# Residual convolutions and attention on 8 cores: every first convolution of image 1 by F(4,3), weights ahead at the head, new orders of work

## The chip, the cores and the metric

The kernel runs on the 8 cores of one Trainium2 chip, each with its own two of 16 images; the cores do not talk to each other. The time is the device time of one launch in microseconds, that of the slowest core.

## What is computed

The input is (16, 64, 64, 64) in float32: image, channel, row, column. First come three residual steps with two 3x3 convolutions each, then a linear attention with two 1x1 convolutions:

```python
for _ in range(3):
    t = relu(conv(x, w1) + b1)
    x = x + (1/3) * (conv(t, w2) + b2)
x = relu(x)
q, k, v = split(einsum(qkv_w, x))          # 8 heads of 8 channels
k = ln(k) * kln_w + kln_b;  v = ln(v) * vln_w + vln_b      # mean and std over a head's 8 channels
kv = einsum('bhnd,bhne->bhde', k, v) / N   # sum over all 4096 pixels
ret = einsum('bhnd,bhde->bhne', q, kv) + x
u = gelu(einsum(o1_w, ret));  u = einsum(o2_w, u) + x
return gelu(u)
```

## The kernel before

**Layout.** The 128 partitions are 64 channels of the even columns and 64 of the odd ones, so a row of an image is 32 slots (33 with the border). Each 3x3 convolution is then three row taps times two slots of 128x128 weights.

**Two ways to convolve.** A *direct* convolution (`direct`, L827; step name `conv.s.i.c`: step s, image i, chunk c) takes a chunk of 13 rows (the last one 12): x and the weights are each split into a high part (made by ScalarE, `x_high`, L464) and a low part (made by VectorE, `x_low`, L775), and 18 products of 430 columns, three passes of six, go into one bank of PSUM. ScalarE evicts it with the relu (`relu_t`, L474). The very first chunk (L815) is done in float32 with the raw weights.

An *F(4,3)* convolution works on half an image. VectorE makes six planes from the rows (`spread`, L643 to L659), TensorE multiplies each by its own transformed weights in float32 (`prod.k.s.i.h.p`: convolution k, step s, image i, half h, pair of planes p; four products, L848), ScalarE evicts the pairs (`drain`, L491 to L500), and VectorE makes four rows out of six planes (`merge`, L677 to L690, and `ends`, L699). For a first convolution (k = 0) ScalarE then applies the relu (`relu_z`, L508), for a second one (k = 1) VectorE adds the result to x (`update`, L708). GpSimd writes the border columns after each relu (L444, L445).

All second convolutions are done by F(4,3), and of the first ones those that `WINOGRAD` lists, (step, image): before the change steps 0 and 1 of image 1. Step 2 of image 1 and all steps of image 0 are direct.

**Attention.** For each chunk of 16 rows: `relu_x` (ScalarE, L513), `project` (TensorE, L877: k and v), `squares` (ScalarE, L523, L529), `deviation` (VectorE, L713), `root` (ScalarE, L536, L539), `normalise` (VectorE, L724 to L729), `outer` (TensorE, L890: k by v, summed over all four chunks). Then `fold` and `fold_out` turn kv, q and o1 into one matrix per image, and per chunk follow `up` (L922), `gelu` (L545), `down` (L931), `add` (L795) and `finish` (L549) and the store.

**What sets the order.** Three lists written out by hand, `PE_ORDER`, `ACT_ORDER` and `DVE_ORDER`, give each engine its queue; an engine runs its list in order and waits on semaphores counted from the lists. The places of the convolutions in four banks of PSUM and in the tiles for planes, products and results are worked out from these lists too. The loads are issued at the start by SP (x and the second weights) and ScalarE (the first weights), and SP issues the stores. Five products of zeros at TensorE's start (L855) only keep it busy.

Of the kernel before, what the change touches and what calls it, by code (L numbers as in the profile page):

```python
# [78 lines left out]

PE_ORDER = steps_of("""  # L80
    conv.0.0.0 conv.0.0.2 conv.0.0.1 prod.0.0.1.1.0 prod.0.0.1.1.1 prod.0.0.1.1.2 prod.0.0.1.0.1 prod.0.0.1.0.0
    prod.0.0.1.0.2 conv.0.0.3 prod.1.0.0.0.0 prod.1.0.0.0.1 conv.0.0.4 prod.1.0.0.0.2 prod.1.0.1.0.1
    prod.1.0.1.0.2 prod.1.0.1.0.0 prod.1.0.0.1.0 prod.1.0.0.1.2 prod.1.0.0.1.1 prod.1.0.1.1.1 prod.1.0.1.1.2
    prod.1.0.1.1.0 conv.1.0.0 conv.1.0.1 conv.1.0.2 conv.1.0.4 prod.0.1.1.1.0 prod.0.1.1.1.2 prod.0.1.1.0.0
    prod.0.1.1.0.1 prod.0.1.1.0.2 prod.0.1.1.1.1 conv.1.0.3 prod.1.1.0.0.1 prod.1.1.0.0.0 prod.1.1.0.0.2
    prod.1.1.0.1.0 prod.1.1.0.1.2 prod.1.1.1.1.1 prod.1.1.1.1.2 prod.1.1.1.1.0 prod.1.1.1.0.2 prod.1.1.1.0.1
    prod.1.1.0.1.1 conv.2.0.0 conv.2.0.1 prod.1.1.1.0.0 conv.2.0.2 conv.2.0.4 conv.2.0.3 prod.1.2.0.0.2
    prod.1.2.0.0.1 prod.1.2.0.0.0 prod.1.2.0.1.0 conv.2.1.4 prod.1.2.0.1.1 prod.1.2.0.1.2 project.0.0
    project.0.1 conv.2.1.1 project.0.2 project.0.3 conv.2.1.0 outer.0.1 outer.0.0 conv.2.1.2 outer.0.3
    outer.0.2 conv.2.1.3 prod.1.2.1.0.0 prod.1.2.1.0.1 prod.1.2.1.0.2 prod.1.2.1.1.1 prod.1.2.1.1.0 fold.0.0  # L90
    prod.1.2.1.1.2 project.1.0 project.1.1 fold.0.1 fold.0.2 project.1.3 fold.0.3 project.1.2 outer.1.0 up.0.0
    up.0.1 outer.1.1 outer.1.3 down.0.1 outer.1.2 down.0.0 fold.1.0 up.0.3 up.0.2 fold.1.1 down.0.3 fold.1.2
    down.0.2 fold.1.3 up.1.0 up.1.1 up.1.2 down.1.0 up.1.3 down.1.1 down.1.2 down.1.3
""")
ACT_ORDER = steps_of("""
    w1_high x_high.0.0.0 x_high.0.0.1 x_high.0.0.2 x_high.0.0.3 relu_t.0.0.0 relu_t.0.0.2 relu_t.0.0.1
# [892 lines left out]
```

## Time and profile before

| | |
|---|---|
| median of 3 runs | 215.06 us (214.02 to 229.27) |
| the profiled execution's own time | 214.19 us |
| its span on the slowest core | 212.4 us (all cores: 207.4 to 212.4) |
| TensorE products busy | 197.7 us (93%) |
| TensorE weight loads busy | 163.4 us (77%) |
| VectorE busy | 176.8 us (83%) |
| ScalarE busy | 93.7 us (44%) |
| POOL busy | 10.4 us (5%) |
| loads | first weights 385 KB, second weights 672 KB, x in 8 chunks of 264 KB |

PE is TensorE, PEld its weight loads, DVE VectorE, ACT ScalarE, POOL GpSimd. The profile is of one execution, on the slowest of the cores. A stretch of an engine's busy time can hold overlapping instructions, since one starts before the last one has ended; the price of a step is then read from its start to the next one's start. PEclk is TensorE's granted clock as a share of full speed (2.4 GHz). A float32 product shows as two instructions in the trace, and as one in the code. "Chain of waits" is the chain of work that ended last, followed back from the last instruction.

### The profile page before, as it was taken

Reading aid. Unit: us, or ns where it says so; the run is one execution under the profiler, and the core shown is the slowest. Engines: PE = TensorE matmul, PEld = TensorE weight load, DVE = VectorE, ACT = ScalarE, POOL = GpSimd, SP = SyncE. Lnnn points to the kernel's source line nnn. Section 1 sums busy time; section 2 is a strip of 40 time slices with the busy share of each in tenths; the row PEclk is TensorE's granted clock in tenths of the full one; section 3 lists DMA queues with packets and bytes.
Section 4 is the critical chain, followed back from the end, with each engine's and each line's share of the span. In section 5 each row is a group of like instructions: output and inputs, shape, how many; then the busy total and the mean of one; then the engine's idle time right before and its main releaser. Section 6 shows DMA issues by size and latency. Waiting matters only on the chain.

```text
span 212.4 us, 3001 instructions; the slowest of 8 cores (207.4 to 212.4 us)
## 1 busy us (share of the span) xinstructions
PE 197.7 (93%) x1052; PEld 163.4 (77%) x1052; DVE 176.8 (83%) x348; ACT 93.7 (44%) x160; POOL 10.4 (5%) x84
## 2 busy tenths in 40 slices
PE   7699999999996999999999999999999996869892
PEld 6269889988895998888889899898889884834330
DVE  0599999999999995989979999969696899983423
ACT  2421334434523023454352443448971349992453
POOL 7000000100000000010000000000000000000000
PEclk9999999999999799999999999999999999696999
DMA  5960000000000000000000000000000000001215
GB/s 123 260 230 0 0 5 0 0 0 0 3 0 2 0 2 3 0 0 0 0 0 3 0 0 3 2 0 0 3 0 0 3 2 0 3 0 49 99 49 197
DMA packets 2606, 5.52 MB, mean 26 GB/s; under 512 B 288, under 2 KB 288, under 8 KB 2592
## 3 DMA queue, kind: packets, MB, share of 16 engines
q1 hardware_dynamic: 2448, 4.95, 7.4%
q10 hardware_dynamic: 144, 0.39, 0.7%
q8 instruction: 8, 0.13, 0.3%
q14 instruction: 6, 0.05, 0.1%
HBM read 3.25 MB, written 2.10 MB: 25 GB/s over the span
## 4 chain that ended last, share of the span: by engine, by line
PE 56%; DVE 16%; ACT 8%; issue 4%; DVEq 0%
PE ps L848 25%; PE ps L827 19%; PE ps L931 4%; PE ps L877 3%; PE ps L922 3%; ACT squares L529 3%; DVE m L679 2%; PE ps L890 2%; DVE sums L677 2%; DVE z L699 1%; ACT kv_more L523 1%; DVE xs L708 1%; DVE z L689 1%; DVE z L690 1%; DVE ahead L643 1%
## 5 line engine op out<-in xcount | busy, mean ns | idle before, releaser
L848 PE MATMUL ps<-planes,w_planes 128*128 128x256 f32 (+1 forms) x384 | 85.7, 380 | 0.0
L848 PEld LDWEIGHTS ps<-planes,w_planes 128*128 128x128 f32 x384 | 71.9, 188 | 11.5
L474 ACT ACTIVATE ts<-ps,first_w 128x429 f32<-128x429 f32 (+1 forms) x20 | 12.2, 611 | 45.4 <-PE ps L827 42.8
L827 PE MATMUL ps<-x_high,w_high 128*128 128x430 f32 (+1 forms) x114 | 27.6, 379 | 2.2 <-DVE x_low L775 2.0
L827 PE MATMUL ps<-x_low,w_high 128*128 128x430 f32 (+1 forms) x114 | 25.7, 362 | 0.0
L827 PEld LDWEIGHTS ps<-x_high,w_high 128*128 128x128 f32 x114 | 21.3, 193 | 5.2 <-issue 3.4
L827 PE MATMUL ps<-x_high,w_low 128*128 128x430 f32 (+1 forms) x114 | 25.1, 355 | 0.0
L827 PEld LDWEIGHTS ps<-x_low,w_high 128*128 128x128 f32 x114 | 22.1, 195 | 0.8
L827 PEld LDWEIGHTS ps<-x_high,w_low 128*128 128x128 f32 x114 | 21.3, 188 | 0.7
L500 ACT ACTIVATE m<-ps 128x512 f32<-128x512 f32 x24 | 14.2, 593 | 16.9 <-PE ps L848 16.9
L646 DVE TENSOR_TENSOR stepped<-ts 128x1056 f32<-128x1056 f32 x12 | 15.0, 1250 | 0.0
L708 DVE TENSOR_TENSOR xs<-xs,z 128x1024 f32<-128x1024 f32 x12 | 14.6, 1221 | 0.2
L677 DVE TENSOR_TENSOR sums<-m 128x512 f32<-128x512 f32 (+1 forms) x16 | 11.0, 689 | 4.3 <-ACT m L491 2.5
L491 ACT ACTIVATE m<-ps 128x528 f32<-128x528 f32 x12 | 7.3, 610 | 14.4 <-PE ps L848 14.4
L795 DVE TENSOR_TENSOR x_stage<-ps,x_stage 128x512 f32<-128x512 f32 x8 | 5.5, 691 | 9.8 <-PE ps L931 9.8
L464 ACT ACTIVATE x_high<-xs 128x528 fp32r<-128x528 f32 x16 | 9.8, 639 | 5.3 <-DVE xs L708 5.0
L775 DVE TENSOR_TENSOR x_low<-xs,x_high 128x528 fp32r<-128x528 f32 x16 | 11.1, 702 | 1.0 <-ACT x_high L464 1.0
L877 PE MATMUL ps<-kvw,x_stage 64*128 64x112 f32 x128 | 10.0, 310 | 2.0 <-ACT x_stage L513 2.0
L699 DVE TENSOR_TENSOR z<-z,m 128x512 f32<-128x512 f32 (+1 forms) x16 | 11.0, 691 | 0.8
L877 PEld LDWEIGHTS ps<-kvw,x_stage 64*128 64x128 f32 x128 | 9.2, 216 | 3.1 <-issue 3.1
L679 DVE SCALAR_TENSOR_TENSOR m<-m,sums 128x512 f32<-128x512 f32 (+1 forms) x16 | 11.1, 696 | 0.6
L659 DVE SCALAR_TENSOR_TENSOR planes<-stepped 128x528 f32<-128x528 f32 x16 | 11.2, 700 | 0.0
(118 smaller groups left out, 228.6 us busy)
## 6 DMA issues: line engine op xcount, KB each, us to landing
xs<-in_x SPq DMA_DIRECT2D x8, 264.0 KB, 8.6
out<-x_stage SPq DMA_DIRECT2D x8, 256.0 KB, 2.0
rest_w<-in_rest_in SPq DMA_DIRECT2D x1, 672.0 KB, 9.1
first_w<-in_first_in ACTq DMA_DIRECT2D x1, 385.0 KB, 6.9
```

Source lines behind the costliest of these rows:

```text
L474: nc.scalar.activation(ts[i][:, 1 + first:1 + end, :].rearrange("p r s -> p (r s)"), ps[:, CONV_BANK["conv", s, i, c], 0:(end - first) * P ...
L500: main = nc.scalar.activation(to, taken, ACT.Copy)
L646: vec.tensor_tensor(stepped.rearrange("p c r w -> p (c r w)"), flat[:, 2 * PITCH:(2 + HALF_ROWS) * PITCH], flat[:, 0:HALF_ROWS * PITCH], A ...
L659: vec.scalar_tensor_tensor(to[:, :, 4:6], stepped[:, :, 0:2], -4.0, stepped[:, :, 2:4], ALU.mult, ALU.add).then_inc(planes_made, 1)
L677: vec.tensor_tensor(both, pluses, minuses, ALU.add).then_inc(summed, 1)
L679: vec.scalar_tensor_tensor(minuses, minuses, -2.0, both, ALU.mult, ALU.add).then_inc(summed, 1)
L699: vec.tensor_tensor(rows, rows, m[M_TILE[stage]][:, 4:6, 0:width], ALU.add).then_inc(z_ended, 1)
L708: vec.tensor_tensor(rows, rows, new, ALU.add).then_inc(x_updated, 1)
L775: vec.tensor_tensor(whole_rows(x_part[1][i], c), whole_rows(xs[i], c), whole_rows(x_part[0][i], c), ALU.subtract).then_inc(x_ready, 1)
L827: last = mm(ps[:, CONV_BANK[step], 0:count], w1_part[w][:, r, slot, :], x_part[x][i][:, at:at + count], start=n == 0, stop=n == len(terms) ...
L848: last = mm(to, w_planes[k][:, plane, P * slot:P * (slot + 1)], tile[:, :, at:at + width], start=slot == 0, stop=slot == 1)
L877: last = mm(ps[:, bank + q, FREE * n:FREE * (n + 1)], pixels[half, P * n:P * (n + 1)], kvw[half].rearrange("p t h d -> p (t h d)"), start= ...
```

## The change

`WINOGRAD` gets (2, 1): the first convolution of image 1 is by F(4,3) in all three steps. All three lists are laid anew; the whole diff of them would tell a reader little, so of PE_ORDER stand here its lines around the third step.

```diff
-WARM_PRODUCTS, WARM_COLUMNS = 5, 256
+WARM_PRODUCTS, WARM_COLUMNS = 4, 256
...
-WINOGRAD = ((0, 1), (1, 1))
+WINOGRAD = ((0, 1), (1, 1), (2, 1))
...
 PE_ORDER = steps_of("""
...
-    prod.1.1.0.1.1 conv.2.0.0 conv.2.0.1 prod.1.1.1.0.0 conv.2.0.2 conv.2.0.4 conv.2.0.3 prod.1.2.0.0.2
-    prod.1.2.0.0.1 prod.1.2.0.0.0 prod.1.2.0.1.0 conv.2.1.4 prod.1.2.0.1.1 prod.1.2.0.1.2 project.0.0
-    project.0.1 conv.2.1.1 project.0.2 project.0.3 conv.2.1.0 outer.0.1 outer.0.0 conv.2.1.2 outer.0.3
+    prod.1.1.1.1.0 prod.1.1.1.0.1 prod.1.1.1.0.0 prod.1.1.1.0.2 conv.2.0.1 conv.2.0.0 conv.2.0.2 conv.2.0.3
+    conv.2.0.4 prod.0.2.1.0.1 prod.0.2.1.0.0 prod.0.2.1.0.2 prod.0.2.1.1.0 prod.0.2.1.1.1 prod.1.2.0.0.1
+    prod.1.2.0.0.0 prod.1.2.0.0.2 prod.0.2.1.1.2 prod.1.2.0.1.1 prod.1.2.0.1.2 prod.1.2.0.1.0 warm.9.63
...
+        def load_x(engine, i, c):
+            engine.dma_start(whole_rows(xs[i], c), x[:, i, C1_ROWS * c:C1_ROWS * (c + 1), :].rearrange(
+                "p r s -> p (r s)")).then_inc(x_in[i][c], 16)
...
         def _(sp):
+            sp.dma_start(first_w[:, :], first_in).then_inc(first_weights, 16)
             for i in range(OWN):
                 for c in range(C1_CHUNKS):
-                    sp.dma_start(whole_rows(xs[i], c), x[:, i, C1_ROWS * c:C1_ROWS * (c + 1), :].rearrange(
-                        "p r s -> p (r s)")).then_inc(x_in[i][c], 16)
-                if i == 0:
-                    sp.dma_start(rest_w[:, :], rest_in).then_inc(rest_weights, 16)
+                    if (i, c) != (0, 0):
+                        load_x(sp, i, c)
+            sp.dma_start(rest_w[:, :], rest_in).then_inc(rest_weights, 16)
...
         def _(act):
-            act.dma_start(first_w[:, :], first_in).then_inc(first_weights, 16)
+
+            load_x(act, 0, 0)
...
+                if kind == "warm":
+
+
+                    closed = any(name[0] == "fold" for name in PE_ORDER[:PE_ORDER.index(step)])
+                    bank = SMALL_BANK[0] if closed else SMALL_BANK[1]
+                    for _n in range(step[1]):
+                        mm(ps[:, bank, BANK - CH:], w1_raw[:, 0, 0:P], w1_raw[:, 0, 0:CH],
+                           start=True, stop=True)
```

The filler steps (`warm.n.m`) are n products of 64 columns into columns of a bank that nobody reads: 5 behind the first chunk, 16 ahead of step 1 and 9 ahead of image 1's last second convolution. They wait for nothing.

**The head, SP's queue.** `first_w` are the first weights, `xs` the chunks of x, `rest_w` the second weights. Before:

```order
## SP: 6 rows
0 L384 UNCONDITIONAL_BRANCH
1 L388 DMA xs<-in_x 128x528 x4
2 L391 DMA rest_w<-in_rest_in 128x1344
3 L388 DMA xs<-in_x 128x528 x4
4 L396 DMA out<-x_stage 128x512 x8
```

and now:

```order
## SP: 6 rows
0 L391 UNCONDITIONAL_BRANCH
1 L393 DMA first_w<-in_first_in 128x770
2 L386 DMA xs<-in_x 128x528 x7
3 L398 DMA rest_w<-in_rest_in 128x1344
4 L403 DMA out<-x_stage 128x512 x8
```

The first weights lead SP's queue, the second weights have gone behind all of x, and chunk 0 of image 0 has gone to ScalarE's queue, where the first weights were.

**The third step on TensorE**, from the last direct convolution of image 0 to attention. Before, image 1's direct chunks (six products each pass, three passes a chunk) lay among the projections (L877) and the outer products (L890) of image 0:

```order
60 L877 MATMUL ps<-kvw,x_stage 128x112 x16
61 L827 MATMUL ps<-x_high,w_high 128x430 x6
62 L827 MATMUL ps<-x_low,w_high 128x430 x6
63 L827 MATMUL ps<-x_high,w_low 128x430 x6
64 L890 MATMUL ps<-ts 64x64 x16
65 L827 MATMUL ps<-x_high,w_high 128x430 x6
66 L827 MATMUL ps<-x_low,w_high 128x430 x6
67 L827 MATMUL ps<-x_high,w_low 128x430 x6
68 L890 MATMUL ps<-kv_more 64x64 x16
```

and now (L856 is the F(4,3) product, 264 columns wide in a first convolution, L873 the filler, L893 the projection, L906 the outer product):

```order
53 L856 MATMUL ps<-planes,w_planes 128x264 x20
54 L856 MATMUL ps<-planes,w_planes 128x256 x12
55 L856 MATMUL ps<-planes,w_planes 128x264 x4
56 L856 MATMUL ps<-planes,w_planes 128x256 x12
57 L873 MATMUL ps<-first_w 128x64 x9
58 L856 MATMUL ps<-planes,w_planes 128x256 x8
59 L893 MATMUL ps<-kvw,x_stage 128x112 x16
60 L856 MATMUL ps<-planes,w_planes 128x256 x16
61 L893 MATMUL ps<-kvw,x_stage 128x112 x24
62 L906 MATMUL ps<-kv_more 64x64 x8
```

No direct chunk of image 1 is left; image 0's outer products have gone behind every convolution.

**The end of the convolutions on VectorE.** An update of x is the `xs<-xs,z` row, a sum of squares the `TENSOR_REDUCE`; a normalisation is a product, a reciprocal and a product. Before, behind the last update of image 0 (digits behind a name are the image or the tile):

```order
261 L708 TENSOR_TENSOR xs0<-xs0,z1 128x4x8x32
262 L713 TENSOR_REDUCE std0<-squares1 128x128
263 L713 TENSOR_REDUCE std0<-squares0 128x128
264 L724 TENSOR_TENSOR scale0<-ts0 128x64
265 L726 RECIPROCAL scale0<-scale0 128x64
266 L729 TENSOR_TENSOR ts0<-ts0,scale0 128x8x64
267 L724 TENSOR_TENSOR scale0<-ts0 128x64
```

and now, behind the last updates of image 1:

```order
316 L716 TENSOR_TENSOR xs1<-xs1,z0 128x4x8x32
317 L707 TENSOR_TENSOR z1<-z1,m1 128x2x256
318 L721 TENSOR_REDUCE std0<-squares1 128x128
319 L716 TENSOR_TENSOR xs1<-xs1,z1 128x4x8x32
320 L721 TENSOR_REDUCE std0<-squares0 128x128
321 L732 TENSOR_TENSOR scale0<-kv_more0 128x64
322 L734 RECIPROCAL scale0<-scale0 128x64
323 L737 TENSOR_TENSOR kv_more0<-kv_more0,scale0 128x8x64
```

Before, all four sums and normalisations of image 0 stood ahead of image 1's last spreads; now three of the sums stand ahead of the last update and the rest behind it.

## Rows read from the trace of the kernel before

**Rows 1.** Cores: span and mean granted clock of TensorE, two of eight.

```profile
core 0: 212.4 us, clock 0.975
core 1: 207.6 us, clock 0.984
```

**Rows 2.** Timeline, VectorE, core 0, then core 1: start, duration, instruction.

```profile
7.78 0.43 DVE L574 TENSOR_TENSOR sums<-first_w 128x256 f32<-128x256 f32 x1 [6.57 <-DMA first_w<-in_first_in]
...
5.30 0.42 DVE L574 TENSOR_TENSOR sums<-first_w 128x256 f32<-128x256 f32 x1 [4.09 <-DMA first_w<-in_first_in]
```

**Rows 3.** Busy us (x instructions) by stretch: PE, PEld, DVE, ACT, POOL; PEclk, DMA share, GB/s.

```profile
2.00:5.30 3.30, 3.30 (x10) 2.55 (x8) 0.00 (x0) 0.52 (x1) 2.76 (x19) 1.00 0.88 195
68.50:143.90 75.40, 75.22 (x356) 67.31 (x356) 68.59 (x123) 27.91 (x50) 2.68 (x22) 0.98 0.00 1
...
179.90:190.90 11.00, 7.75 (x87) 6.04 (x87) 10.44 (x20) 10.11 (x18) 0.00 (x0) 0.84 0.01 1
190.90:200.00 9.10, 9.10 (x35) 3.62 (x36) 2.92 (x9) 3.32 (x6) 0.00 (x0) 0.81 0.15 58
```

**Rows 4.** Waits of the whole span: us in total, times, longest us.

```profile
DVE ahead L643 <- POOL ts L445: 3.0, 3, 1.7
...
DVE sums L677 <- ACT m L491: 2.5, 1, 2.5
...
PE ps L827 <- DVE x_low L775: 2.0, 1, 2.0
...
DVE scale L724 <- ACT ts L539: 1.8, 1, 1.8
...
DVE sums L677 <- ACT m L500: 1.7, 1, 1.7
...
DVE x_low L775 <- ACT x_high L464: 1.0, 2, 0.7
```

**Rows 5.** Timeline of VectorE: start us, us, instruction, [idle before].

```profile
74.78 0.71 DVE L643 SCALAR_TENSOR_TENSOR ahead<-xs 128x528 f32<-128x528 f32 x1
...
78.68 0.71 DVE L643 SCALAR_TENSOR_TENSOR ahead<-ts 128x528 f32<-128x528 f32 x1
...
85.04 0.71 DVE L677 TENSOR_TENSOR sums<-m 128x528 f32<-128x528 f32 x1 [2.49 <-ACT m L491]
...
87.97 0.71 DVE L699 TENSOR_TENSOR z<-z,m 128x528 f32<-128x528 f32 x1
88.67 0.71 DVE L677 TENSOR_TENSOR sums<-m 128x528 f32<-128x528 f32 x1
...
135.22 1.32 DVE L775 TENSOR_TENSOR x_low<-xs,x_high 128x528 fp32r<-128x528 f32 x2
...
147.70 2.07 DVE L713 TENSOR_REDUCE std<-squares 128x128 f32<-128x896 f32 x2
...
178.65 1.21 DVE L708 TENSOR_TENSOR xs<-xs,z 128x1024 f32<-128x1024 f32 x1
...
187.81 0.26 DVE L724 TENSOR_TENSOR scale<-kv_more 128x64 f32<-128x64 f32 x1
...
189.30 0.27 DVE L724 TENSOR_TENSOR scale<-kv_more 128x64 f32<-128x64 f32 x1
```

**Rows 6.** Chain of waits: start us, us, blocks of products (x instructions).

```profile
77.10 10.88 PE ps L848 x48
...
91.56 19.03 PE ps L848 x88
...
119.74 10.51 PE ps L827 x54
```

**Rows 7.** Chain of waits at the end, same columns.

```profile
193.13 2.01 PE ps L931 x2
...
201.08 3.00 PE ps L922 x6
...
207.53 1.11 PE ps L931 x2
```

More of the change, by code:

```diff
@@ L80 @@
 PE_ORDER = steps_of("""
[L81 to L85, printed above, removed]
@@ L94 @@
+    down.0.0 outer.1.3 down.0.1 fold.1.0 up.0.2 fold.1.1 up.0.3 fold.1.2 down.0.2 fold.1.3 down.0.3 up.1.0
+    up.1.1 down.1.0 up.1.2 down.1.1 up.1.3 down.1.2 down.1.3
 """)
 ACT_ORDER = steps_of("""
[L96 to L98 removed]
@@ L109 @@
[L109 to L112 removed]
+    x_high.0.0.0 x_high.0.0.1 x_high.0.0.2 w1_high x_high.0.0.3 relu_t.0.0.1 relu_t.0.0.2 relu_t.0.0.0
@@ L113 @@
+    finish.0.1 gelu.1.0 gelu.1.1 finish.0.2 gelu.1.2 finish.0.3 gelu.1.3 finish.1.1 finish.1.0 finish.1.2
+    finish.1.3
 """)
 DVE_ORDER = steps_of("""
-    w1_planes x_low.0.0.0 w1_low x_low.0.0.2 x_low.0.0.1 w2_planes x_low.0.0.3 spread.0.0.1.1 spread.0.0.1.0
-    spread.1.0.0.0 merge.0.0.1.1 merge.0.0.1.0 ends.0.0.1.1 ends.0.0.1.0 rest spread.1.0.1.0 merge.1.0.0.0
-    spread.1.0.0.1 ends.1.0.0.0 spread.1.0.1.1 update.0.0.0 merge.1.0.0.1 x_low.1.0.0 ends.1.0.0.1
-    merge.1.0.1.0 x_low.1.0.1 ends.1.0.1.0 update.0.0.1 update.0.1.0 merge.1.0.1.1 x_low.1.0.2 ends.1.0.1.1
@@ L129 @@
-    add.0.2 fold_out.1.4 add.1.0 add.1.1 add.1.2 add.1.3
+    w1_planes x_low.0.0.1 x_low.0.0.0 w1_low x_low.0.0.2 x_low.0.0.3 spread.0.0.1.0 spread.0.0.1.1 rest
+    w2_planes spread.1.0.0.0 merge.0.0.1.1 merge.0.0.1.0 ends.0.0.1.1 ends.0.0.1.0 spread.1.0.0.1
+    spread.1.0.1.1 spread.1.0.1.0 merge.1.0.0.0 merge.1.0.0.1 ends.1.0.0.0 ends.1.0.0.1 update.0.0.0
+    update.0.0.1 x_low.1.0.0 merge.1.0.1.1 x_low.1.0.1 merge.1.0.1.0 x_low.1.0.2 ends.1.0.1.1 ends.1.0.1.0
+    update.0.1.1 update.0.1.0 x_low.1.0.3 spread.0.1.1.0 spread.0.1.1.1 spread.1.1.0.0 merge.0.1.1.0
@@ new lines @@
+    spread.1.1.0.1 ends.0.1.1.0 merge.0.1.1.1 ends.0.1.1.1 merge.1.1.0.0 spread.1.1.1.1 ends.1.1.0.0
+    spread.1.1.1.0 update.1.0.0 merge.1.1.0.1 x_low.2.0.0 ends.1.1.0.1 x_low.2.0.1 update.1.0.1 merge.1.1.1.0
+    merge.1.1.1.1 x_low.2.0.2 ends.1.1.1.0 ends.1.1.1.1 update.1.1.0 update.1.1.1 x_low.2.0.3 spread.0.2.1.0
+    spread.0.2.1.1 spread.1.2.0.0 merge.0.2.1.0 spread.1.2.0.1 ends.0.2.1.0 merge.0.2.1.1 merge.1.2.0.0
+    ends.0.2.1.1 ends.1.2.0.0 update.2.0.0 spread.1.2.1.1 merge.1.2.0.1 spread.1.2.1.0 ends.1.2.0.1
@@ new lines @@
+    deviation.0.1 update.2.0.1 merge.1.2.1.1 deviation.0.0 ends.1.2.1.1 merge.1.2.1.0 update.2.1.1 ends.1.2.1.0
+    deviation.0.3 update.2.1.0 deviation.0.2 normalise.0.3 normalise.0.0 normalise.0.2 normalise.0.1
+    deviation.1.0 fold_out.0.0 deviation.1.1 fold_out.0.1 normalise.1.0 fold_out.0.2 deviation.1.2 fold_out.0.3
+    deviation.1.3 fold_out.0.4 normalise.1.1 normalise.1.2 normalise.1.3 add.0.0 fold_out.1.0 add.0.1
+    fold_out.1.1 fold_out.1.2 fold_out.1.3 fold_out.1.4 add.0.2 add.0.3 add.1.0 add.1.1 add.1.2 add.1.3
```

57 lines of the change are left out of this document (25 added, 32 removed).

## The prediction, made before the changed kernel ran

> **What bounds the kernel now.** I read the spans of the cores first, then the busy time by stretch, then who waited for whom, then the chain of waits, and last the timeline of VectorE for the price of each step. The slowest core ends at 212.4 us and core 1 at 207.6 [rows 1]. Part of that difference is there at the start: VectorE gets the first weights at 7.78 us on core 0 and at 5.30 on core 1 [rows 2].
>
> From 68.5 to 143.9 us TensorE is busy for 75.22 of 75.40 us, and the chain of waits runs through its blocks alone; VectorE is busy for 68.59 there [rows 3]. Before 68.5 the chain is VectorE's. So this is no kernel with one bound. From the first weights (7.78) to the end of the last update of x (178.65 + 1.21 = 179.9) VectorE has 172.1 us, and its idle times in it are five groups, 2.5 + 3.0 + 1.7 + 1.8 + 1.0 = 10.0 us [rows 4, 5]. It works for 162.1 us of 172.1. A change that takes work from TensorE and gives work to VectorE can win at most those 10.0 us less what it gives.
>
> **The change on TensorE.** It removes one direct convolution, five chunks of 18 products. Three chunks of 18 (one of them short) take 10.51 us, so five take 17.5. It adds 6 pairs of planes, which as one image's first convolution take 10.88 us [rows 6]. That saves 6.6 us. Of a step (after the change all three are alike) TensorE then has 17.5 + 10.9 and twelve pairs of the second convolutions at 19.03 / 11 = 1.73, 20.8 us: together 49.2. The 30 filler products stand where TensorE would wait; each group can delay the next convolution only if that is ready by then, and I take nothing for them.
>
> **The change on VectorE.** A spread takes 3.90 us from its first instruction to the next one's (74.78 to 78.68), a merge 2.93 (85.04 to 87.97), the ends 0.70 (87.97 to 88.67), a low part of x 0.66 (two in 1.32) [rows 5]. Added are two of each of the first three, 15.1 us; removed are four low parts, 2.6. Net +12.5 us. This is more than the 10.0 us that VectorE had idle: **VectorE is the bound after the change**. Of a step it has six spreads, six merges, six ends, four updates of 1.13 and four low parts: 23.4 + 17.6 + 4.2 + 4.5 + 2.6 = 52.3 us against TensorE's 49.2, and those are per step near the same, which matters below.
>
> ScalarE gets six evictions and two relus of z for five relus and four high parts of x. It is busy for 27.91 of 75.40 us in the fullest convolution stretch [rows 3], so this costs nothing unless its queue order delays something. POOL's borders get fewer.
>
> **The move of image 0's attention.** Before the last update VectorE now does the four sums of squares (1.03 each, 2.07 for two) and four normalisations (1.49 each, 187.81 to 189.30) of image 0 and three small evictions [rows 5]: 4.1 + 6.0 + 0.6 = 10.7 us. In the new order only three of the sums stand ahead of it, 3.1. So 7.6 us go behind the last update. VectorE's work from the weights to the last update is 162.1 + 12.5 - 7.6 = 167.0 us.
>
> **The head.** Now the weights (385 KB, ACT's queue) share the engines with the first chunks on SP's. After the change only one chunk (264 KB) can be ahead of or beside them. From 2.0 to 5.3 us the queues moved 195 GB/s [rows 3], 644 KB, which is the 649 KB of both. So the weights land near 5.3; core 1 has them then even now. The gain is bounded by 5.0 and 7.8 (no gain, if a single late engine was the cause); I take 5.6, nearest to the sum of bytes. The other chunks and the second weights come behind. The DMA has carried 3.25 MB by some 14 us now, and VectorE asks for the second weights only after three low parts and two spreads more than before, so I cost that at nothing.
>
> The Trainium skill (DMA: Bandwidth & Descriptors, Issuing engines are not separate DMA queues) says that DMAs of SP and ACT run on the same 16 engines and interleave. By that rule the swap of queues is worth nothing by itself and only the bytes ahead count; had the weights a share of their own, 385 KB at 195 GB/s would have landed near 4.0. The trace agrees with the rule: alone on their queue they still took until 7.78 on core 0 [rows 2].
>
> **Waits that stay.** By following the new orders with these durations I find VectorE waiting 1.3 us at its first merge (TensorE's fifth pair of image 1 comes late) and 0.5 at the last ones; I take 2.2 in all. The bounds are 0 and the 10.0 us of now [rows 4]; the low end is nearer because TensorE has 3 us less than VectorE in each step. The last update then ends at 5.6 + 167.0 + 2.2 = 174.8 us, 5.1 sooner than now.
>
> **The tail.** Now VectorE's last normalisation ends 11.0 us behind the last update, at 190.9. After the change one more sum, four more normalisations and three evictions are in that stretch: 11.0 + 1.0 + 6.0 + 0.6 = 18.6. It ends at 193.4, **2.5 us later than now**. Here the gain is given back.
>
> Behind it TensorE now needs 21.5 us to the end of the span. A 512-column product takes 0.945 us (eight from 201.08 to 207.53 + 1.11), and 3.8 us lie between the last one and the end [rows 7]. After the change there remain, in TensorE's order, one outer product (0.6), five such products of image 0 (4.7), four folds (1.0), eight products of image 1 (7.6) and the 3.8: 17.7 us. Near 193 one product took 2.01 us instead of 0.945 [rows 7], where the mean granted clock was 0.81 [rows 3]; I expect one such loss, 1.1. So 193.4 + 17.7 + 1.1 = 212.2 us for the slowest core, against 212.4. The profiled execution's time is 214.19, 1.8 over its span. Forecast: **214.0 us**. The median of the runs shown, 215.06, is 0.9 above that execution, within their scatter.
>
> **The rivals.** A 2% difference, 4.3 us, is about what a measurement of this kernel can tell from no change.
>
> *The floor is reached.* VectorE never waits, the weights land at 5.0 and the tail keeps its clock: 5.0 + 167.0 + 18.6 + 17.7 = 208.3, 210.1 us. For it speaks that TensorE has less in each step; against it, that VectorE's idle times now are mostly for a chain through ScalarE and POOL [rows 4], which get no shorter.
>
> *VectorE's waits stay, and the kernel is slower.* A step's chain (update, high part, low part, convolution, relu, border, spread, product, eviction, merge) passes through both engines, and they are within 3.1 us of each other. TensorE lost 2.0 us waiting for a low part near 68 us [rows 4], and its mean clock from 68.5 to 143.9 is 0.98, some 1.5 us more. If TensorE loses more than about 3 us in a step, the third step's first products of image 1 come late and VectorE waits at its merges. With 10.0 us of waits as now, the time is 214.0 + 7.8 = 221.8.
>
> *A cold tail.* From the last convolution products to the first 512-column ones TensorE has only attention's short products, spread over some 20 us. Now that stretch, 11 us long, already has a mean clock of 0.84 [rows 3]. If the clock is at its lower level (1.2 GHz) for the outer products and all of image 0's products, five of them pay 0.945 more, less the 1.1 counted: 214.0 + 3.6 = 217.6. The Trainium skill (TensorE: Matmul & The Clock Gate, What's actually happening) has the throttled state as the default and activity as what releases it. By that rule this is the case to expect if those groups are too thin, and the third filler, placed ahead of them, wouldn't help.
>
> *The head does not change.* If the 7.78 us come from a straggling DMA engine rather than from the bytes ahead, VectorE starts as now: 216.2.
>
> **How the numbers follow.** Forecast 0.50; floor 0.12; waits stay 0.17; cold tail 0.13; head unchanged 0.08. Faster by over 2% needs 210.8 or less against the median: a good half of the floor's chance and little else, 0.08. Slower needs over 219.4: nearly all of the waits' chance, 0.15. Within 2%: 0.77. The range is 210.2 to 219.0: it takes in half of the floor's case, the cold tail and the unchanged head, and leaves out most of the waits' case.
>
> **What would show it.** Weights on VectorE at about 5.6 us on core 0. VectorE busy for about 189 us (176.8 + 12.5), its idle groups between the weights and the last update some 2 us. The last update at 174.8, the last normalisation at 193.4, the two being 18.6 apart. TensorE with gaps in the third step where now it is full. The spans of the cores closer to each other, since what sets them is then the same work of VectorE. The prediction is wrong if VectorE's idle time in the convolutions is over 5 us, if the last update comes before 172, or if 512-column products take 1.9 us beyond 195 us.

## The result and the profile after

The changed kernel takes **217.81 us** in the median of four runs (217.34 to 218.21), the kernel before, timed beside it, 214.6: a ratio of 1.0158, interval [1.0114, 1.0202]. The forecast was 214.0 us and no change. The time lies in the range given (210.2 to 219.0) and within the 2% that were called no change, but it is slower, beyond its interval, where nothing was expected. Two further timings of the same kernel gave 1.0211 [1.0152, 1.0271] and 1.0213 [1.0178, 1.0248], so the loss is 1.6 to 2.1%, some 4 us. Some executions of either kernel fell in a slower state of the chip (229.27 us for one of the kernel before): the medians here hold them, the ratios and their intervals leave them out.

The cores first. The columns are those of [rows 1].

```profile
core 0: 210.8 us, clock 0.966
core 1: 215.6 us, clock 0.968
core 2: 212.4 us, clock 0.968
...
core 7: 215.4 us, clock 0.967
```

The slowest now ends at 215.6 us (212.4 before, [rows 1]). The profiled execution took 217.34 us, 1.7 over its span. The spread between the cores is as wide as before, which already contradicts a forecast that had them closer. Busy time of core 1, from the first part of the page:

```profile
PE 197.6 (92%) x1068; PEld 162.6 (75%) x1068; DVE 187.1 (87%) x372; ACT 91.6 (42%) x159; POOL 9.7 (4%) x78
```

VectorE is busy for 187.1 us, 2 less than the 189 forecast. Now the head, on TensorE's timeline (start us, us, instruction, [idle before]). Core 1 first:

```profile
1.26 3.78 PE L863 MATMUL ps<-g 128*128 128x256 f32 x8 [1.26 <-DVE g L762]
7.91 7.50 PE L823 MATMUL ps<-xs,first_w 128*128 128x429 f32 x12 [2.87 <-DMA xs<-in_x]
15.25 1.22 PE L873 MATMUL ps<-first_w 128*128 128x64 f32 x10
16.28 1.02 PE L835 MATMUL ps<-x_high,w_high 128*128 128x430 f32 x4
```

and the same place on core 0:

```profile
6.25 4.56 PE L823 MATMUL ps<-xs,first_w 128*128 128x429 f32 x12 [1.20 <-DMA xs<-in_x]
10.64 1.22 PE L873 MATMUL ps<-first_w 128*128 128x64 f32 x10
11.68 1.41 PE L835 MATMUL ps<-x_high,w_high 128*128 128x430 f32 x6
```

The same twelve passes of the first convolution take 7.50 us on core 1 and 4.56 on core 0. Core 1 had been idle for 2.87 us ahead of them, core 0 for 1.20. The second convolution starts at 16.28 and at 11.68. Before the change, with five products of zeros ahead and 1.90 us of idle time, the slowest core had

```profile
7.80 6.04 PE L815 MATMUL ps<-xs,first_w 128*128 128x429 f32 x12 [1.90 <-DMA first_w<-in_first_in]
13.81 1.42 PE L827 MATMUL ps<-x_high,w_high 128*128 128x430 f32 x6
```

so the second convolution starts 2.5 us later than it did. That the passes are slow by TensorE's clock is seen on core 3, whose first convolution takes 6.24 us (columns as in [rows 3], the granted clock is the third figure from the end):

```profile
9.00:10.00 1.00, 1.00 (x2) 0.34 (x1) 1.00 (x4) 0.99 (x3) 0.00 (x0) 0.50 0.86 292
```

On core 1 the column reads 1.00 all through, so there the low clock is inferred from lengths: the eight instructions of zeros, 256 columns each, take 3.78 us, 0.47 each, and 48 instructions of 264 columns from 26.80 us on take 10.88 us, 0.23 each. The idle time alone does not tell how slow the convolution gets: core 6 has 0.79 us of it and takes 6.37 us.

VectorE's timeline of core 1 has the start of the work on the weights (DMA, line 582) and its two longest waits in the convolutions:

```profile
7.38 0.42 DVE L582 TENSOR_TENSOR sums<-first_w 128x256 f32<-128x256 f32 x1 [6.18 <-DMA first_w<-in_first_in]
...
36.55 0.71 DVE L685 TENSOR_TENSOR sums<-m 128x528 f32<-128x528 f32 x1 [4.59 <-ACT m L499]
...
87.71 0.71 DVE L685 TENSOR_TENSOR sums<-m 128x528 f32<-128x528 f32 x1 [0.70 <-ACT m L499]
```

The weights come at 7.38 us, not at 5.6, and the wait at the first merge is 4.59 us, not 1.3. ScalarE's eviction, which ends it, waits for TensorE. The chain of waits of core 1 (start, us, block) says the same:

```profile
0.81 6.97 DMA xs<-in_x
7.91 7.50 PE ps L823 x12
15.41 1.06 PE ps L873 x10
16.48 10.33 PE ps L835 x54
26.80 10.88 PE ps L856 x48
37.68 3.52 PE ps L835 x18
...
62.50 3.52 PE ps L873 x32
66.02 17.39 PE ps L835 x90
83.40 14.34 PE ps L856 x64
98.40 0.70 DVE sums L685
```

Up to 98 us it is TensorE's chain. It begins with the first chunk of x and passes through both filler groups (L873); only from 98.4 on is it VectorE's. What the head loses on TensorE is therefore paid in full. The eight cores of this execution agree: from the start of the second convolution to the end of the last update it is 160.9 us on every one, whether it starts at 11.31 us (core 5) or at 16.28 (core 1). The time of the weights does not set it: cores 1 and 3 both have them at 7.38 us, but core 3 starts its second convolution at 14.90 and ends its last update at 175.8, both 1.4 us ahead of core 1.

Then the stretches of core 1 (columns as in [rows 3]):

```profile
68.50:144.00 75.50, 75.06 (x360) 66.71 (x359) 74.18 (x138) 24.16 (x43) 2.92 (x24) 1.00 0.00 1
144.00:176.00 32.00, 27.65 (x180) 23.78 (x178) 31.56 (x58) 21.46 (x36) 0.60 (x4) 0.97 0.00 1
176.00:196.50 20.50, 15.65 (x189) 12.41 (x189) 18.49 (x38) 15.65 (x27) 0.00 (x0) 0.71 0.00 1
```

From 68.5 to 144 both engines are full: TensorE 75.06 and VectorE 74.18 of 75.50 us, where VectorE had 68.59 of 75.40 before [rows 3]. From 176 to 196.5, between the last update and the last normalisation, TensorE's mean granted clock is 0.71.

The slowest core step by step, in us (the last update and the last normalisation are read as the ends of their rows on VectorE's timeline):

| | before, core 0 | forecast | after, core 1 |
|---|---|---|---|
| first weights on VectorE | 7.78 | 5.6 | 7.38 |
| second convolution starts | 13.81 | – | 16.28 |
| last update ends | 179.9 | 174.8 | 177.2 |
| last normalisation ends | 190.9 | 193.4 | 196.8 |
| span | 212.4 | 212.2 | 215.6 |

The convolutions gained 2.7 us by the last update (179.9 to 177.2), the attention behind it took 8.6 more (11.0 to 19.6), and the end gave back 2.7 (21.5 to 18.8).

### The profile page after: what moved, and what is told of

Read it like the earlier page. It is cut to its first block, busy times and chain, and to the rows that moved or that the text cites. A ratio compares the mean times of both kernels' runs of the same rounds, so it can differ in the third digit from the quotient of the medians.

```text
span 215.6 us, 3061 instructions; the slowest of 8 cores (210.8 to 215.6 us)
## 1 busy us (share of the span) xinstructions
PE 197.6 (92%) x1068; PEld 162.6 (75%) x1068; DVE 187.1 (87%) x372; ACT 91.6 (42%) x159; POOL 9.7 (4%) x78
## 4 chain that ended last, share of the span: by engine, by line
PE 54%; DVE 29%; issue 8%; ACT 4%; DMA 3%; DVEq 0%; ACTq 0%
PE ps L856 21%; PE ps L835 14%; PE ps L938 4%; PE ps L947 4%; PE ps L823 3%; DVE xs L716 3%; DMA xs<-in_x 3%; DVE m L687 3%; DVE sums L685 3%; PE ps L893 3%; DVE ahead L651 2%; PE ps L906 2%; DVE z L707 2%; DVE planes L667 2%; PE ps L873 2%
## 5 line engine op out<-in xcount | busy, mean ns | idle before, releaser
L856 PE MATMUL ps<-planes,w_planes 128*128 128x256 f32 (+1 forms) x432 | 96.2, 381 | 0.9 <-DVE planes L665 0.6
L856 PEld LDWEIGHTS ps<-planes,w_planes 128*128 128x128 f32 x432 | 80.8, 188 | 14.9 <-DVE planes L665 0.8
L499 ACT ACTIVATE m<-ps 128x528 f32<-128x528 f32 x18 | 11.0, 611 | 21.1 <-PE ps L856 21.1
L835 PE MATMUL ps<-x_high,w_high 128*128 128x430 f32 (+1 forms) x84 | 19.0, 361 | 0.4 <-DVE x_low L783 0.3
L835 PE MATMUL ps<-x_high,w_low 128*128 128x430 f32 (+1 forms) x84 | 18.5, 355 | 0.0
L835 PE MATMUL ps<-x_low,w_high 128*128 128x430 f32 (+1 forms) x84 | 18.4, 354 | 0.0
L835 PEld LDWEIGHTS ps<-x_high,w_high 128*128 128x128 f32 x84 | 15.3, 188 | 2.0 <-issue 1.0
L893 PE MATMUL ps<-kvw,x_stage 64*128 64x112 f32 x128 | 11.0, 329 | 6.3 <-ACT x_stage L521 6.2
L835 PEld LDWEIGHTS ps<-x_high,w_low 128*128 128x128 f32 x84 | 15.7, 188 | 0.5
L835 PEld LDWEIGHTS ps<-x_low,w_high 128*128 128x128 f32 x84 | 15.7, 188 | 0.5
L893 PEld LDWEIGHTS ps<-kvw,x_stage 64*128 64x128 f32 x128 | 9.9, 235 | 7.4 <-issue 7.2
L823 PE MATMUL ps<-xs,first_w 128*128 128x429 f32 x12 | 7.5, 804 | 2.9 <-DMA xs<-in_x 2.9
L505 ACT ACTIVATE m<-ps,b_third 128x256 f32<-128x256 f32 x12 | 5.6, 469 | 10.1 <-PE ps L856 10.1
```

Source lines behind the costliest of these rows:

```text
L499: main = nc.scalar.activation(to, ps[:, bank:bank + 2, 0:n], ACT.Copy)
L823: last = mm(ps[:, CONV_BANK[step], 0:count], w1_raw[:, r, P * slot:P * (slot + 1)], xs[i][:, at:at + count], start=n == 0, stop=n == 2 * K ...
L835: last = mm(ps[:, CONV_BANK[step], 0:count], w1_part[w][:, r, slot, :], x_part[x][i][:, at:at + count], start=n == 0, stop=n == len(terms) ...
L856: last = mm(to, w_planes[k][:, plane, P * slot:P * (slot + 1)], tile[:, :, at:at + width], start=slot == 0, stop=slot == 1)
L893: last = mm(ps[:, bank + q, FREE * n:FREE * (n + 1)], pixels[half, P * n:P * (n + 1)], kvw[half].rearrange("p t h d -> p (t h d)"), start= ...
```

## The experiments

**Theory A** at the outset: the mechanism of the forecast is right (VectorE bounds the later convolutions), and the difference is the head, where the first convolution runs at the lower clock and fillers stand on TensorE's chain. **Theory B**: the cold tail costs the difference. Other rivals: the six pairs of image 1's first convolution come too late for the first merge because of their place; F(4,3) itself doesn't pay; the fillers cost. All kernels are the changed one with one edit, but where the text says otherwise.

### The loads

`e1_old_loads` puts the loads back as they were: the weights on ACT's queue, all chunks of x and the second weights on SP's.

```diff
-            sp.dma_start(first_w[:, :], first_in).then_inc(first_weights, 16)
...
-                    if (i, c) != (0, 0):
-                        load_x(sp, i, c)
+                    load_x(sp, i, c)
...
-            load_x(act, 0, 0)
+            act.dma_start(first_w[:, :], first_in).then_inc(first_weights, 16)
```

> The changed kernel with the loads as before (weights on ScalarE's queue, x chunks on SP's with the second weights behind image 0), all orders kept. Theory A (the head is TensorE's: what counts is when weights and the first chunk are both there and whether the first convolution runs at the lower clock): about the same as the changed kernel, 217 to 219 us, since the old loads give starts of 5.3 to 8.5 us too. Theory B (the new loads are a gain of 2 us that something else hides): 219.5 to 221. Theory C (the new loads are themselves the loss, x on ScalarE's queue coming late): 214 to 216.

Measured: 218.31 us, 1.0275 [1.0195, 1.0355]; weights at 5.8 to 7.7 us over the cores, slowest span 215.4. The new order of the loads is worth nothing that this run can tell (the interval is wide, and the changed kernel was not timed beside it). With the same old loads the kernel before has five products of zeros and this one four: in the one profiled execution of each, the first convolution takes over 6 us on three of the eight cores there, at most 6.29, and on six here, up to 7.50. In the changed kernel one core of each pair has its weights at 5.4 to 5.8 us and the other at 7.1 to 7.4.

`e8_gated_loads` is the kernel *before*, with SP waiting for the first weights ahead of its second chunk, so that only 649 KB are in the queues:

```diff
+                    if (i, c) == (0, 1):
+                        sp.wait_ge(first_weights, 16)
```

> The kernel before with one line: SP waits for the first weights before it issues the second and all later loads, so that on all cores only the weights and one chunk of x move at first. Theory A (the weights come at 5.3 us on one core of a pair and at 7 to 8.5 on the other because the later chunks of both are in flight too): the weights come at 5 us on all cores, the slowest core ends 1.5 to 2.5 us sooner, 0.988 to 0.993 times before. Theory B (the late core is late by its own DMA engines or by its neighbour, whatever is queued): arrival still spread from 5.3 to 7.5, time as before. Theory C (the chunks held back come too late for the third low part near 12 us): 1 us more.

Measured: 215.95 us, 1.0073 [1.0036, 1.0109]. The even cores have the weights at 5.0 to 5.4 us, the odd ones at 6.4 to 6.9, where the late cores of before had 7.2 to 8.5. The stretches of 1 us show how a pair comes apart (last figure, GB/s), core 0 and then core 1:

```profile
3.00:4.00 1.00, 1.00 (x4) 0.73 (x4) 0.00 (x0) 0.00 (x0) 0.62 (x4) 1.00 0.92 336
```

```profile
3.00:4.00 1.00, 1.00 (x4) 0.73 (x4) 0.00 (x0) 0.00 (x0) 0.62 (x4) 1.00 0.95 228
```

Both have their DMA engines busy for over 90%, but the one moves 336 GB/s and the other 228. What is left of the gain is lost by the later chunks: VectorE on core 1 waits 2.3 us for the high part of a chunk that came late, and the second convolution starts only at 15.13 us. So two things set the weights' arrival. The bytes behind count too. In the changed kernel core 1 moved

```profile
2.00:5.30 3.30, 3.04 (x8) 1.87 (x6) 0.00 (x0) 0.00 (x0) 2.76 (x19) 1.00 0.92 205
5.30:7.40 2.10, 0.00 (x0) 0.00 (x0) 0.02 (x1) 0.00 (x0) 0.18 (x1) 1.00 0.78 186
```

677 thousand bytes by 5.3 us and 391 thousand more by 7.4. Weights and chunk, 649 KB of 1024 bytes, are 665 thousand, and yet the weights were there only at 7.38. And one core of a pair is served more slowly. Why, and which one, stays open.

### The early pairs and the fillers

`e2_early_merge` puts image 1's six pairs back ahead of the fifth chunk's direct convolution (`conv.0.0.4`) and in the order of the kernel before:

```diff
-    conv.0.0.0 warm.5.1 conv.0.0.1 conv.0.0.2 conv.0.0.4 prod.0.0.1.1.0 prod.0.0.1.1.2 ...
+    conv.0.0.0 warm.5.1 conv.0.0.1 conv.0.0.2 prod.0.0.1.1.0 prod.0.0.1.1.1 prod.0.0.1.1.2 ...
```

> The changed kernel with the first six product steps of image 1 in the order of the kernel before (half 1 complete first) and ahead of the fifth direct chunk, ScalarE's evictions likewise. VectorE's wait at its first merge (4.6 us on the slowest core) should be gone. Theory A (TensorE's queue is the chain up to 98 us and VectorE has slack there): 1 to 2.5 us less, 215.3 to 216.8, all of it from the 2.0 us that TensorE stands on a bank near 48 us. Theory B (VectorE is the bound all the way, as predicted): the whole 4.6 less, about 213.2. Theory C (neither): 217.8.

Measured: 221.3 us, 1.0412 [1.0355, 1.0468], a miss for all. The wait at the first merge is gone, but others have come, on VectorE's timeline of core 1:

```profile
43.71 0.71 DVE L648 SCALAR_TENSOR_TENSOR ahead<-ts 128x528 f32<-128x528 f32 x1 [4.85 <-POOL ts L449]
...
90.55 0.71 DVE L682 TENSOR_TENSOR sums<-m 128x528 f32<-128x528 f32 x1 [3.29 <-ACT m L496]
```

VectorE passes the merge and then waits 4.85 us at image 0's second spread: that one needs the fourth chunk's convolution, ahead of which TensorE has the same work as in the changed kernel, so the wait has only moved. The later wait was 0.70 in the changed kernel. With the order the places in PSUM shifted too, so the run is no clean test of the 3 us that it is slower. What it shows is that a late TensorE makes VectorE wait at this place of the program, in whichever order the work stands.

`e3_no_filler` drops all three filler groups (`warm.5.1`, `warm.16.23`, `warm.9.63`).

> The changed kernel without its three groups of filler products. Theory A (the 16 products take 3.5 us and end 1.1 us after the low part they cover is there, so they delay the chain): 1 to 2 us less, 215.8 to 216.8, with a wait of about 2.4 us on TensorE in their place. Theory B (they keep the clock up): without them a stretch at half clock near 66 us costs 1.7 us and the time is 218 to 219.5.

Measured: 217.33 us, 1.0217 [1.0177, 1.0257]. In place of the 16 fillers (3.52 us) core 1 has

```profile
62.66 2.09 PE L834 MATMUL ps<-x_high,w_high 128*128 128x430 f32 x6 [2.38 <-DVE x_low L782]
64.55 2.25 PE L834 MATMUL ps<-x_low,w_high 128*128 128x430 f32 x6
66.64 1.33 PE L834 MATMUL ps<-x_high,w_low 128*128 128x430 f32 x6
```

a wait of 2.38 us and two groups at 2.1 to 2.2 us instead of 1.33. In the changed kernel the fillers keep the clock but end 1.3 us behind the low part of x that TensorE needs (64.74, against 66.02). The one costs about what the other saves. All cores together: from the second convolution to the last update it is 161.4 to 161.8 us on seven of them and 160.1 on core 6, the only one without such slow groups, where the changed kernel has 160.9. So the fillers in this stretch, the 16 above all, save 0.5 to 0.9 us on cores with the slow groups and would cost 0.8 on one without; the five behind the first chunk stand ahead of this stretch and only cost.

### F(4,3) and the orders apart

`c5_changed_again` is the changed kernel once more, as control for this group.

> The changed kernel itself, unedited, so that the kernels beside it are compared on one chip. Every theory expects what it measured: 1.011 to 1.020 times the kernel before.

Measured: 218.75 us, 1.0211 [1.0152, 1.0271].

`e7_orders_alone` keeps the new orders, loads and fillers, but computes the third first convolution of image 1 directly again:

```diff
-WINOGRAD = ((0, 1), (1, 1), (2, 1))
+WINOGRAD = ((0, 1), (1, 1))
...
-    conv.2.0.4 prod.0.2.1.0.1 prod.0.2.1.0.0 prod.0.2.1.0.2 prod.0.2.1.1.0 prod.0.2.1.1.1 ...
+    conv.2.0.4 conv.2.1.0 conv.2.1.1 conv.2.1.2 conv.2.1.3 conv.2.1.4 prod.1.2.0.0.1 ...
```

> The changed kernel with the arithmetic undone: image 1's first convolution in the third step is direct again (5 chunks where the six product steps stood, low and high parts where the spreads stood, no merges); loads, fillers and all other orders as changed. TensorE gets 6.6 us more, VectorE 12.5 us less. Theory A (the chain of the third step is VectorE's, and F(4,3) there costs more than it gives): 2 to 6 us less than the changed kernel. Theory B (TensorE's chain, so F(4,3) is what pays): 4 to 7 us more than the changed kernel.

Measured: 224.99 us, 1.0507 [1.0429, 1.0585], 6.2 us over the control. VectorE's timeline of core 1 has one long wait that the control has not:

```profile
152.30 0.69 DVE L681 TENSOR_TENSOR sums<-m 128x512 f32<-128x512 f32 x1 [16.77 <-ACT m L502]
```

Its chain of waits is TensorE's there, with 126 instructions of direct convolutions in a row:

```profile
123.57 24.46 PE ps L831 x126
```

The 6.2 us are near the 6.6 that the forecast gave F(4,3) on TensorE: in the new orders, which put all of image 1's convolutions ahead of the attention, TensorE bounds the third step as soon as the direct convolution returns, and VectorE idles for 16.77 us at one merge. So in these orders F(4,3) pays, but only 6.2 of the 10.6 us that the new orders, with the head and the fillers, cost without it.

`e6_f43_alone` is the opposite: the kernel *before* with F(4,3) in image 1's third step, its attention interleaved as it was, the six pairs and what belongs to them placed by hand where the direct convolution's chunks had stood.

> The kernel before with one thing changed: the first convolution of image 1 in the third step by F(4,3), its spreads, products, evictions, merges and ends put where the direct chunks and their low parts were, attention of image 0 left between them; loads and the first zeros as before. Theory A (VectorE is the bound from the third step on, its work grows by 12.5 us and only the 6 us that it waited between 140 and 167 us hide a part): 4 to 7 us more than the kernel before, 1.02 to 1.035. Theory B (TensorE is the bound of that step and gets 6.6 us back): 1 to 4 us less. Theory C (the new orders, not the arithmetic, cost the time): equal to before.

Measured: 231.56 us, 1.0814 [1.0744, 1.0884], more than anything expected. On core 2, the slowest, VectorE waits 4.5 and 2.8 us for ScalarE and 1.9 for GpSimd, and TensorE waits 6.7 us in all for planes: a poor placement by hand beside the question. It tells only that the transform cannot be put in without new orders; whether good ones exist with image 0's attention still ahead of the last update stays open.

### VectorE's work in the tail

`e9_short_sums` lets each sum of squares run over four of its seven elements (the other three are left out of the norms), which takes 0.40 us off each of eight sums (1.075 to 0.675).

```diff
-                                  squares[...].rearrange("p q (n d) -> p q n d", d=LAST_D),
+                                  squares[...].rearrange("p q (n d) -> p q n d", d=LAST_D)[:, :, :, 0:4],
```

> The changed kernel with each of the eight sums of squares taken over 4 of its 7 elements (the output is then not the reference's): 512 instead of 896 elements on VectorE, about 0.4 us less each, nothing else changed. Three of them lie ahead of the last update, five behind it. Theory A (VectorE is the bound from the last update to the last normalisation, and in the third step): the stretch from the last update to the last normalisation, 19.6 us, gets 1.8 to 2.2 us shorter, the stretch before it 1 us, the time 3 us. Theory B (the tail is bound by ScalarE's squares or by TensorE's products at the lower clock): 0 to 1 us less in all.

Measured: 216.52 us, 1.0107 [1.0066, 1.0149]. Five of the sums lie behind the last update, 2.0 us. From there to the last normalisation it takes 18.4 to 18.9 us instead of 19.5, and VectorE's waits on core 1 (total, times, longest) have

```profile
DVE outer_sb L746 <- PE ps L907: 2.4, 1, 2.4
```

where the changed kernel has 1.4. Of the 2.0 us 0.6 to 1.1 come out; the rest is a longer wait for TensorE's outer products, at its low clock. VectorE and the cold TensorE bound this stretch together.

### Head and tail

`e4_warm_nine` has nine products of zeros at the head (4 in the changed kernel, 5 before).

```diff
-WARM_PRODUCTS, WARM_COLUMNS = 4, 256
+WARM_PRODUCTS, WARM_COLUMNS = 9, 256
```

> The changed kernel with 9 products of zeros ahead of the first convolution instead of 4, so that TensorE is busy until the first chunk is there. Theory A (the first convolution on the slow cores ran at the lower clock, 7.5 us against 4.56 on core 0, because TensorE stood idle for 2.9 us before it): the slow cores lose nothing there any more, 3 us less, 214.5 to 215.5, and the spans of the cores come within 2.5 us of each other. Theory B (the zeros delay the first chunk by as much as they save, or the lower clock there has another cause): 217 to 219.

`e10_tail_zeros` puts 24 fillers between image 0's and image 1's projections, where TensorE was idle for 6.22 us; they write into bank 0, once ScalarE has emptied it.

```diff
-    ... project.0.2 project.1.0 ...
+    ... project.0.2 warm.24.0 project.1.0 ...
```

> The changed kernel with 24 more filler products where TensorE stands still for 6.2 us ahead of image 1's first projection, so that its clock stays up (mean granted clock 0.71 from 176 to 196.5 us). Theory A (VectorE bounds that stretch and the lower clock is covered): 0 to 1 us less. Theory B (the lower clock delays projections, squares, outer products and the first 512-column products): 2 to 3 us less, the last normalisation 1.4 us and the end another 1 us earlier. The fillers themselves should delay nothing, 5.3 us in a gap of 6.2.

`e11_warm_and_tail` has both, and `e12_fewer_fillers` both, but without the groups of 5 and 16.

> Nine products of zeros at the head and the 24 fillers in the tail together. If both clocks cost what the theories of a cold first convolution and of a cold tail say, 3 to 5 us less than the changed kernel, about the kernel before (0.995 to 1.01 times it). If the loss lies in VectorE's work behind the last update, not over 2 us less: 1.01 times or more.

> As the one before it, without the 5 fillers behind the first chunk and the 16 ahead of the second step. The 16 were seen to be worth nothing net (without them a wait of 2.4 us and on some cores 1.7 us at half clock); the 5 take 1.1 us of TensorE's chain. Expected: equal to the one before it within 1 us, 0.5 us less if the chain from the head is TensorE's.

Measured, against the kernel before: 1.0179 [1.0136, 1.0221]; 1.0106 [1.0064, 1.0148]; 1.0041 [1.0018, 1.0063]; 1.0009 [0.9981, 1.0037]. Each mends something. The two last ran side by side, and without the groups of 5 and 16 the kernel takes 214.36 us for 215.13, 0.8 us less. But the four came from two chips without the changed kernel beside them, so how the loss divides was measured once more, all on one chip. `f2_head_mended` has nine products of zeros and neither group of 5 nor 16; `f3_tail_mended` is e10 again, `f4_both_mended` e12 again.

> The changed kernel unaltered, as the control on this chip. Both theories: 1.016 to 1.021 of the kernel before, the next convolution at 14.9 to 16.3 us and the last update at about 177 on the slowest core, 19.5 us from there to the last normalisation.

> The changed kernel with nine zero products at the head instead of four and without the groups of 5 and 16 fillers; the tail is untouched. Theory A (the loss is mostly the head's): the next convolution starts at 11 to 13.1 us on every core, the wait at the first merge falls from 4.6 to about 1.3, the last update comes 3 us earlier, and the time is 2.5 to 3 us under the control. Theory B (the loss is mostly the cold tail's): what the head gives comes out as under 1 us.

> The changed kernel with 24 fillers between image 0's and image 1's projections; the head is untouched. Theory A: 0.5 to 1 us under the control. Theory B: 2 us or more under it. Both: the last normalisation 18.6 us behind the last update instead of 19.5, the mean granted clock over the span near 0.985 instead of 0.967.

> Both edits together. If head and tail are parts of one sum, as both theories say, it gains what the two gain apart: 3 to 4 us under the control, within 0.3% of the kernel before. If the gain of one hides in a wait of the other (the tail's fillers stand ahead of a later projection once the head is quick), it gains a microsecond less than their sum.

| | us | ratio to before | second convolution starts | last update ends, latest core | from there to last normalisation |
|---|---|---|---|---|---|
| changed | 218.71 | 1.0213 [1.0178, 1.0248] | 11.1 to 15.1 | 176.0 | 19.5 |
| head | 215.47 | 1.0081 [1.0053, 1.0109] | 11.3 to 12.9 | 174.5 | 19.6 |
| tail | 216.68 | 1.0130 [1.0103, 1.0157] | 11.1 to 16.3 | 177.2 | 18.6 |
| both | 214.29 | 1.0028 [1.0003, 1.0053] | 11.4 to 12.7 | 174.2 | 18.7 |

By the ratios the head gives 0.0132, 2.8 us of 213.9, the tail 0.0083, 1.8 us, and both 0.0185, 4.0 us: near their sum, 4.6; the difference is within the intervals. Theory A gave the head its right price and the tail too low a one (0.5 to 1); theory B had the tail nearly right and the head wrong. On the slowest core, core 4 in both, the last update comes 2.6 us earlier with the head mended (176.0 to 173.4), where theory A had 3, but that core had its weights at 7.70 us in the one execution and at 5.66 in the other; the latest of all cores gained 1.5. The 2.8 us of the head are those of the nine products and of the two filler groups together. With nine products alone (e4) the second convolution starts at 13.55 us on the latest core, where it is 15.1 to 16.7 in the executions with the changed head, and 12.9 with the fillers gone too; and on all eight cores of e4 it is again 160.9 us from there to the last update.

The head is seen cleanly on two cores with their weights at 7.4 us: core 1 of the changed kernel, above, and core 7 of "both":

```profile
8.27 4.48 PE L823 MATMUL ps<-xs,first_w 128*128 128x429 f32 x12
12.73 1.43 PE L835 MATMUL ps<-x_high,w_high 128*128 128x430 f32 x6
```

TensorE runs products of zeros right up to the first convolution and the first convolution takes 4.48 us instead of 7.50. The second starts 3.5 us earlier, and VectorE waits in the convolutions

```profile
DVE sums L685 <- ACT m L499: 2.6, 2, 1.3
```

2.6 us in two places instead of 5.3. Its last update ends at 174.2, 3.0 us earlier. On cores with early weights the nine products are too many: there the first convolution starts at 7.3 to 8.3 us, and in the changed kernel at 5.8 to 6.3. In this execution it costs nothing, but by little: core 7 ends at 212.4 us and core 1, with early weights, at 212.2. In the five profiled executions with nine products the first convolution takes 4.48 to 4.56 us on all 40 cores, with up to 1.36 us of idle time ahead of it.

The tail: TensorE's timeline of the changed kernel, core 1, and of the tail mended, core 6. On both the last update ends at 177.2.

```profile
178.53 2.05 PE L893 MATMUL ps<-kvw,x_stage 64*128 64x112 f32 x16 [6.22 <-ACT x_stage L521]
180.51 1.12 PE L906 MATMUL ps<-kv_more 128*64 128x64 f32 x16
181.56 3.44 PE L893 MATMUL ps<-kvw,x_stage 64*128 64x112 f32 x32
```

```profile
178.52 1.15 PE L896 MATMUL ps<-kvw,x_stage 64*128 64x112 f32 x16 [0.73 <-issue]
179.72 0.69 PE L909 MATMUL ps<-kv_more 128*64 128x64 f32 x16
180.34 2.39 PE L896 MATMUL ps<-kvw,x_stage 64*128 64x112 f32 x32
```

Behind an idle time of 6.22 us sixteen short products take 2.05 us and the next 32 take 3.44; with the fillers in that gap they take 1.15 and 2.39. The mean granted clock from 174 to 195 us is 0.92 there, against 0.71 on core 4 of the control over the same stretch.

## Why the prediction was right and wrong

**The bound: right from 98 us on, wrong ahead of it.** The chain of waits is TensorE's until 98.4 us, where the forecast made VectorE the bound from the weights on. Behind that VectorE bounds the convolutions, with 74.18 of 75.50 us busy; but TensorE, which was to show gaps in the third step, is busy for 75.06. VectorE's idle time in the convolutions, 5.3 us, is over the 5 us that the forecast named as a sign of being wrong, and the spans of the cores did not come closer.

**F(4,3)'s price on TensorE: right.** 6.6 us by the rows; in the changed kernel's chain five direct chunks take 17.39 us (at 66.02) and six pairs of a first convolution 10.88 (at 26.80), 6.5 apart; and the whole kernel loses 6.2 between e7 and its control.

**From the weights to the last update: right in the sum on core 1, wrong in both terms.** Forecast 167.0 of work and 2.2 of waits, 169.2; on core 1 of the changed kernel 169.8 (7.38 to 177.2), of which 5.3 are the two waits at merges and 164.5 all else. The work was counted 2.5 too high; it agrees with the busy time, 2 under the forecast. The wait at the first merge was 3.3 too low (1.3, measured 4.59), since I followed the orders on from a TensorE that starts its second convolution with the price that the kernel before had. It costs 1.24 where the head is warm. On core 2 the weights did come near the forecast's time, at 5.80 us, and the last update ended at 172.55: 2.4 us sooner than 5.80 + 169.2. So the forecast's 174.8 lies near the slowest core's 177.2 partly by luck, as one error took from the other.

**The head: the term that failed.** I took 2.2 us of gain, weights at 5.6, and got 0.4. The step was "From 2.0 to 5.3 us the queues moved 195 GB/s [rows 3], 644 KB, which is the 649 KB of both. So the weights land near 5.3". That rate is core 0's, which had its weights at 7.78; the arrival at 5.3 is core 1's, and core 1 of the kernel before moved

```profile
2.00:5.30 3.30, 3.30 (x10) 2.56 (x8) 0.00 (x1) 0.53 (x2) 2.76 (x19) 1.00 0.98 285
```

941 thousand bytes by then, where weights and chunk are 665 thousand. The rate of one core doesn't date another's arrival, and it was wrong that only one chunk can be ahead of or beside the weights: bytes behind the weights are moved with them. The rule that the Trainium skill gives (DMA: Bandwidth & Descriptors, Issuing engines are not separate DMA queues) is that both queues run on the same 16 engines. The loads of e1 agree: with the weights back on ScalarE's queue they come at 5.8 to 7.7 us, for 5.4 to 7.4. I didn't cost at all what the diff also does there, four products of zeros for five. TensorE sits idle for 2.87 us ahead of the first convolution, the convolution takes 7.50 instead of 6.04 us, and five fillers (1.06 us) stand behind it on a chain that is TensorE's until 98 us: together the 2.5 us by which the second convolution is late. "I take nothing for them" was wrong for the five; the 16 of the second step end 1.3 us late but save about as much (e3). The rival "head does not change" (216.2) was too mild, as it didn't foresee a worse head.

**The attention moved: right.** 18.6 us were forecast from the last update to the last normalisation and 19.6 measured, of which 1.4 are a wait for outer products that TensorE made at its low clock. The 18.6 stand on all cores when the tail is warm (18.6 to 18.7).

**The cold tail: right as a mechanism, counted half.** The forecast had 1.1 us for it and the rival 3.6 more. Mending most of it gives 1.8 us. Its place was only partly as the rival had it. Image 0's first two 512-column products took 3.23 us on core 1 instead of 1.89, but the later ones stand at 1.05 in the chain, where the forecast had 0.945; the projections and outer products ahead were the colder part. The first two stay slow with the fillers in place too (3.61 us on core 6), so that part isn't mended by them. By the rule of the Trainium skill (TensorE: Matmul & The Clock Gate, What's actually happening), the low state is the default and activity releases it. The tail agrees, 2.05 us against 1.15 for the same sixteen products, and so does core 3's head, with a granted clock of 0.50 behind 3.03 us of idle time; on core 1's head the granted clock does not show it, and only the lengths agree, 7.50 us against 4.48.

**The end.** 17.7 + 1.1 forecast, 18.8 measured on core 1. That it fits so well is luck in part: on the other cores of this execution it took 18.7 to 20.6 us, and on the slowest core of a further one (f1) 21.1.

In sum for the span of the slowest core, measured less forecast: weights +1.8, VectorE's work -2.5, its waits +3.1, tail +1.0, end 0.0: +3.4 us, and 215.6 - 212.2 is 3.4. With head and tail mended the kernel takes 214.29 us, the 214.0 of the forecast, but it gets there with weights at 7.4 us and less work, so that is no proof of each term. No version beat the kernel before. By the forecast's sums what F(4,3) saves on TensorE is spent by its transforms and by the attention behind the last update on VectorE; no run takes these two apart.

## What to carry to other kernels

Follow the chain from its first transfer on: where it is TensorE's there, as here, a microsecond of low clock or of fillers in the first 15 us is paid at the end in full (160.9 us on all eight cores, whatever the start), even though another engine is the bound later. Price a filler against the wait that it fills on the slowest core, and where TensorE will idle between phases, ask what clock the next phase starts with. A rate and an arrival that are put together in one sum have to come from the same core.

## What the runs showed of the hardware

Two neighbouring cores with the same program are served unequally at the start: 336 against 228 GB/s from 3 to 4 us with DMA engines over 90% busy on both, in e8, and weights 1.1 to 2.0 us apart in e8 and in the changed kernel, where the early core was one of each pair. And the granted clock doesn't tell of every slow stretch: it reads 0.50 in core 3's first convolution (6.24 us), but over the longer one of core 1 the stretch reads

```profile
7.90:15.40 7.50, 7.49 (x14) 3.79 (x15) 7.33 (x16) 4.21 (x6) 0.00 (x0) 1.00 0.83 273
```

a granted clock of 1.00, while the passes took 7.50 us instead of 4.5. In the first microseconds the lengths of the passes have to be read, not the clock's column.
